# An eight-head and two sixteen-head attentions: outputs computed transposed from 32-column stationary v, scores over 64-row slices, and new instruction orders

## The chip, the cores and the metric

The kernel runs on one core of a Trainium2 chip. The metric is the device time of one execution in microseconds (us), compared as the median of several runs. The engines are named as in the profile: PE (matrix multiply) with PEld (its weight load), DVE (vector), ACT (scalar and activation functions), POOL (GpSimd) and SP (which issues the transfers).

## The reference

A batch of 32 sequences of 256 positions with 256 features goes through two layers. Cut to what matters:

```python
# layer 0, on x seen as (., 512, 256) or on 32 x 256 rows alike; H = 16 heads of 16
h1 = ln(x);  x = attn(h1, h1, a1...) + x            # "a": self attention, 256 keys
h2 = ln(x);  x = attn(h2, context, a2...) + x       # "x": cross attention, 77 keys
h3 = ln(x);  a, g = split(h3 @ ff_w1 + ff_b1);  x = (a * gelu(g)) @ ff_w2 + ff_b2 + x   # "b", "c"
def attn(...):   # q, k, v rounded to 8-bit steps, the softmax rounded to steps of 1/255
    sim = einsum('bhid,bhjd->bhij', fq(q), fq(k)) * DH ** -0.5
    out = einsum('bhij,bhjd->bhid', fq(softmax(sim)), fq(v));  return out @ wo + bo
# layer 1; 8 heads of 32
x = x + mha(ln(x), ln(context))                     # "y": cross attention in fp32, 77 keys
U = (ln(x) @ W_in.T + b_in) @ Bmat                  # "d"
s_t = silu(s_{t-1} @ A.T) + u_t                     # a scan over the 256 positions
out = x + states @ Cmat + mod
```

## The kernel before

The 32 sequences are worked on in 16 pairs (512 rows: four tiles t of 128 rows). One pair goes through the stages n (first layer norm and q, k, v), a, x, b, c, y and d; the stages of five pairs are interleaved in one round of a software pipeline (`LEAD` says which pair a stage works on). Rounds -1 to 3 and 15 to 18 are written out and only partly filled; rounds 4 to 14 are a hardware loop with one body. After the rounds come the scan (255 dependent steps) and a closing stage.

What sets the order of the work is four lists written out by hand, `PE_ORDER`, `ACT_ORDER`, `DVE_ORDER` and `POOL_ORDER`: each names the steps of one round on one engine. Engines run their list strictly in order and wait on semaphores at the start of a step. `PE_BANKS` gives each dense product one of two PSUM banks (`bankG`); a step waits until the last reader of its bank is done. Scores go to `bankS` (two halves), the turned probabilities to `bankT` (one), the attention outputs to `bankO` (one).

An attention in steps. For a, a group g is 4 heads of one tile t (16 groups): `a_scores:g` (PE) > `a_max:g` (DVE, row maxima) > `a_exp:g` (ACT, four exponentials with their sums) > `a_factor:g` (DVE) > `a_probs:g` (POOL, rounds the probabilities) > `a_probs_turn:g` (PE, transposes) > `a_probs_T:g` (DVE, into `pt_s`) > `a_attend:g` (PE, into `bankO`). For x a cell v is 8 heads of a tile (8 cells, `x_...` likewise, `x_factor` summing on DVE). For y the scores are 8 heads of a tile (4 steps `y_scores:t`), `y_max`, `y_exp`, `y_sum`, then `y_probs_turn` and `y_attend` with 4 heads each (8 steps).

In this kernel an attend has the probabilities as the stationary operand and 16 (a, x) or 32 (y) columns of v as the moving one, so that `bankO` holds positions by features. What follows for each tile is a copy out of `bankO` (`a_out`, `x_out` on ACT; `y_out` on DVE, which also divides by the softmax sum), two 128x128 transposes (`a_oturn`, `x_oturn`, `y_oturn` on PE), a second copy (`a_out_T`, `x_out_T`, `y_out_T` on ACT) and the output projection (`a_oproj`, `x_oproj`, `y_oproj` on PE), whose result DVE adds to x (`a_res`, `x_res`, `y_res`). Scores of x and y multiply all 128 rows of q by a k that POOL has masked to one head per column block (`a_mask`, `b_mask`); scores of a already use 32-row slices.

Of the lines in the rows below: L1179 is `a_scores`, L1192 `a_probs_turn`, L1206 `a_attend`, L1263 and L1292 `x_scores` and `x_attend`, L1353 and L1385 `y_scores` and `y_attend`, L1092 any fp32 transpose, L1097, L1104 and L1116 projections, L1309 `b_gate` and `b_up`, L1332 `c_down`, L1401 `d_drive` (a 64-column stationary), L890 and L908 `a_max` and `a_probs_T`, L635 `a_exp`. An fp32 product is recorded as two instructions.

Of the kernel before, what the change touches and what calls it, by code (L numbers as in the profile page):

```python
# [47 lines left out]
FIRST_INTS = [0, 1, 2, 4, 6, 7, 8, 9, 10, 11]  # L48
N_PROJECTIONS, N_INTS = 10, 12
# [5 lines left out]
def steps_of(text):  # L55
# [17 lines left out]
    c_turn:0 a_attend:7 c_turn:1 a_probs_turn:8 a_oproj:0 a_scores:13 a_oturn:1 a_attend:8 a_probs_turn:9
    b_gate:0 a_scores:14 a_probs_turn:10 a_oproj:1 b_up:0 c_query3:0 a_probs_turn:11 a_attend:9 a_scores:15
    a_attend:10 c_query3:1 a_probs_turn:12 b_gate:1 y_scores:0 a_attend:11 a_probs_turn:13 a_project:7
    y_scores:1 a_probs_turn:14 a_attend:12 a_attend:13 y_scores:2 b_gate:2 a_probs_turn:15 b_up:1 a_oturn:2
    y_probs_turn:0 a_attend:14 a_attend:15 a_oproj:2 y_probs_turn:1 a_oturn:3 y_scores:3 y_attend:0
    y_probs_turn:2 a_oproj:3 y_attend:1 y_probs_turn:3 b_gate:3 y_attend:2 y_oturn:0 y_probs_turn:4 y_attend:3
    b_up:2 a_turn:0 y_attend:4 a_turn:1 y_probs_turn:5 y_oproj:0 a_project:8 a_project:9 b_gate:4 y_oturn:1
    y_probs_turn:6 x_scores:0 y_attend:5 x_scores:1 y_probs_turn:7 b_up:3 y_oproj:1 x_scores:2 b_gate:5 b_gate:6  # L80
    x_scores:3 y_attend:6 y_oturn:2 b_gate:7 y_oproj:2 y_attend:7 x_scores:4 b_up:4 x_scores:5 x_probs_turn:0
    b_key3 n_turn:0 x_probs_turn:1 x_attend:0 n_turn:1 y_oturn:3 x_probs_turn:2 x_attend:1 n_project:0
    n_project:1 x_oturn:0 x_probs_turn:3 x_scores:6 x_attend:2 b_up:5 y_oproj:3 x_attend:3 x_scores:7
    x_probs_turn:4 n_project:2 x_oproj:0 x_probs_turn:5 n_project:3 n_project:4 b_up:6 n_project:5 b_up:7
    x_oturn:1 x_attend:4 x_probs_turn:6 x_attend:5 x_oproj:1 x_oturn:2 x_probs_turn:7 x_oproj:2 x_attend:6
    x_attend:7 x_oturn:3 b_value3 x_oproj:3
# [4 lines left out]
    1010110110 1010101010 1001001001 1010101010 1010100101 0100110101 010100010  # L91
# [1407 lines left out]
```

## Time and profile before

| what | value |
|---|---|
| median of 3 runs | 2676.66 us (2674.26 to 2679.39) |
| the profiled execution | 2671.8 us, span 2670.0 us |
| PE matmul busy | 2367.7 us, 89% of the span |
| PE weight load busy | 1563.8 us, 59% |
| DVE / ACT / POOL busy | 1940.7 (73%) / 1497.6 (56%) / 1149.3 us (43%) |
| mean granted PE clock | 0.939 |

The span falls into four parts: loading and the first rounds up to 616 us, ten further rounds to 2050 us, the last rounds to 2450 us, and the scan with the closing stage. Busy times of PE are modelled (each matmul's record goes on after the next has begun), so the distance between the starts of two blocks is the better measure of what a block costs, where nothing is waited for.

### The profile page before, as it was taken

What the parts mean: (1) busy time and instruction counts of PE and PEld (TensorE: products, weight loads), DVE (VectorE), ACT (ScalarE), POOL (GpSimd) and SP (SyncE); (2) the same over time, 40 slices, a digit from 0 to 9 for tenths busy, and PEclk for the clock granted to TensorE, in tenths of its full rate; (3) what the DMA queues carried; (4) which work ended last, traced back from release to release, by engine and by line L of the source; (5) the groups of instructions that cost most, each with busy time, mean ns of one, the idle gap of its engine ahead of it and who ended that gap; (6) DMA issues with size and microseconds to landing.
All of it is one profiled execution on the core that took longest, in us unless ns stands there. A gap on an engine that the chain in (4) does not pass through costs nothing.

```text
span 2670.0 us, 50023 instructions
## 1 busy us (share of the span) xinstructions
PE 2367.7 (89%) x15050; PEld 1563.8 (59%) x15067; DVE 1940.7 (73%) x4516; ACT 1497.6 (56%) x3645; POOL 1149.3 (43%) x1767
## 2 busy tenths in 40 slices
PE   4668899999999898989899999989898989887997
PEld 3444666566666565656566566666565666554554
DVE  3787879887888888888878887888888887522012
ACT  2556665756574757566575757574757575323320
POOL 1555545454463636454545455363635454210000
PEclk9678999999999899999899998999999999998996
DMA  5000000000000000000000000000000000000024
GB/s 160 1 3 1 4 1 19 1 19 1 17 4 4 17 3 18 1 20 1 20 1 20 1 20 1 4 17 4 17 1 20 1 12 1 8 8 17 8 89 148
DMA packets 45640, 47.96 MB, mean 18 GB/s; under 512 B 5067, under 2 KB 44971, under 8 KB 45099
## 3 DMA queue, kind: packets, MB, share of 16 engines
q1 hardware_dynamic: 45355, 44.47, 5.4%
q8 instruction: 141, 2.31, 0.4%
q14 instruction: 144, 1.18, 0.2%
HBM read 27.68 MB, written 16.78 MB: 17 GB/s over the span
## 4 chain that ended last, share of the span: by engine, by line
PE 71%; DVE 15%; issue 7%; ACT 4%; POOL 1%; SPq 1%; DMA 1%; DVEq 1%; ACTq 0%; POOLq 0%
PE bankG L1309 14%; PE bankG L1097 10%; PE bankG L1332 8%; PE bankG L1116 6%; DVE nmA L890 4%; PE bankG L1104 4%; PE bankO L1385 4%; PE bankG L1092 3%; PE bankT L1192 3%; PE bankT L1433 3%; PE bankS L1449 2%; PE bankS L1353 2%; ACT p_s L635 2%; PE bankT L1277 2%; PE bankT L1092 2%
## 5 line engine op out<-in xcount | busy, mean ns | idle before, releaser
L635 ACT ACTIVATE p_s<-bankS,biA,scale 128x256 f32<-128x256 f32 x1024 | 563.4, 563 | 179.1 <-DVE biA L893 164.8
L529 POOL TENSOR_SCALAR pq_s<-p_s,rA 128x256 f16<-128x256 f32 x1024 | 496.0, 484 | 381.6 <-DVE rA L899 279.8
L1309 PE MATMUL bankG<-hB,w_s 128*128 128x512 f32 x1024 | 493.7, 605 | 13.0 <-DVE gates L994 5.4
L890 DVE TENSOR_REDUCE nmA<-bankS 128x4 f32<-128x1024 f32 x256 | 311.1, 1215 | 49.6 <-PE bankS L1179 49.1
L545 POOL TENSOR_TENSOR pm<-p_s,r 128x616 f32<-128x616 f32 x128 | 157.2, 1228 | 414.0 <-DVE r L965 408.4
L1309 PEld LDWEIGHTS bankG<-hB,w_s 128*128 128x128 f32 x1024 | 181.2, 190 | 173.4 <-issue 131.4
L1332 PE MATMUL bankG<-w_s,gates 128*128 128x256 f32 x1024 | 261.5, 404 | 0.8 <-DVE v L987 0.8
L1192 PE MATMUL bankT<-ident,pq_s 128*128 128x128 f16 x2048 | 173.6, 233 | 78.8 <-DVE pt_s L908 73.7
L618 ACT ACTIVATE rawA<-bankG,round_s,inv_step 128x512 f32<-128x512 f32 (+2 forms) x160 | 121.4, 759 | 206.4 <-PE bankG L1097 138.4
L1192 PEld LDWEIGHTS bankT<-ident,pq_s 128*128 128x128 f16 x2048 | 137.3, 104 | 151.2 <-DVE pt_s L908 67.4
L1332 PEld LDWEIGHTS bankG<-w_s,gates 128*128 128x128 f32 x1024 | 195.9, 200 | 39.7 <-issue 13.5
L635 ACT ACTIVATION_READ_ACCUMULATOR p_s<-bankS,biA,scale 128x1 f32 x1024 | 208.2, 203 | 0.0
L908 DVE TENSOR_SCALAR pt_s<-bankT 128x1024 bf16<-128x1024 f16 x256 | 175.1, 684 | 43.7 <-PE bankT L1192 24.3
L943 DVE TENSOR_REDUCE mx<-bankS 128x8 f32<-128x616 f32 x192 | 152.1, 792 | 74.6 <-PE bankS L1353 51.8
L488 POOL TENSOR_TENSOR xr<-xr,rows_s 128x256 f32 (+1 forms) x256 | 183.5, 735 | 13.5 <-DVE xnB L772 5.7
L1097 PE MATMUL bankG<-hA,wsq_s 128*128 128x512 f32 x384 | 182.1, 611 | 5.7 <-ACT hA L580 3.8
L1086 DVE TENSOR_TENSOR xr<-bankG,xr 128x256 f32 x64 | 25.8, 422 | 199.8 <-PE bankG L1444 195.3
L946 DVE TENSOR_TENSOR p_s<-bankS,mx 128x308 f32<-128x308 f32 x384 | 165.9, 474 | 6.6
L1179 PE MATMUL bankS<-kA,qA 32*128 32x512 bf16 x512 | 108.6, 424 | 63.2 <-ACT p_s L635 45.6
L1116 PE MATMUL bankG<-wsq_s,oTA 128*128 128x256 f32 x512 | 145.2, 408 | 6.9 <-ACT hC L580 3.8
L1385 PEld LDWEIGHTS bankO<-v,p3T 77*128 77x128 f32 x1024 | 130.1, 192 | 14.1 <-issue 7.9
L667 ACT ACTIVATE p_s<-p_s,scale 128x616 f32<-128x616 f32 x128 | 101.6, 805 | 60.5 <-DVE p_s L946 60.2
(159 smaller groups left out, 4663.5 us busy)
## 6 DMA issues: line engine op xcount, KB each, us to landing
xr<-in_x SPq DMA_DIRECT2D x16, 512.0 KB, 3.9
out<-xr SPq DMA_DIRECT2D x16, 512.0 KB, 2.9
xr<-out SPq DMA_DIRECT2D x32, 256.0 KB, 2.7
out<-xr SPq DMA_DIRECT2D x32, 256.0 KB, 2.2
wsq_s<-in_wsq SPq DMA_DIRECT2D x4, 768.0 KB, 9.8
cx<-in_ctx SPq DMA_DIRECT2D x16, 154.0 KB
w_s<-in_w SPq DMA_DIRECT2D x1, 2048.0 KB, 13.3
w_s<-in_w SPq DMA_DIRECT2D x1, 1024.0 KB, 13.4
```

The lines of the kernel that those rows point to most:

```text
L488: pool.tensor_tensor(xi, xi, rows_s[:, row], ALU.add).then_inc(xb[ln].sem, 1)
L529: pool.tensor_scalar(pq1[:, g % 2, h], p1[:, g % 3, h], rA[:, g, h:h + 1], SHIFT, ALU.mult, ALU.add).then_inc(a_q.sem, 1)
L635: act.activation(p1[:, g % 3, h], bankS[:, 2 * (g % 2) + h // 2, h % 2 * T:(h % 2 + 1) * T], ACT.Exp, bias=biA[:, g, h:h + 1], scale=scale ...
L890: dve.tensor_reduce(nmA[:, g], bankS[:, half:half + 2].rearrange("p n (h m) -> p (n h) m", h=2), AX, ALU.max, negate=True).then_inc(a_mx.s ...
L908: dve.tensor_scalar(pt_s[:, g % 2], bankT16, -SHIFT, 255.0, ALU.add, ALU.min).then_inc(a_pt.sem, 1)
L946: ins = dve.tensor_tensor(p2[:, slot, 4 * e:4 * e + 4], banks[:, e], mx[:, n, 4 * e:4 * e + 4].unsqueeze(2).to_broadcast([P, 4, M]), ALU.s ...
L1097: mm = pe.matmul(bank[:, 0:n], wsq_s[:, w, s, c * P:(c + 1) * P], h[:, s, 0:n], start=(s == 0), stop=(s == NC - 1))
L1116: mm = pe.matmul(bankG[:, G.bank[name, t], 0:D], oT[:, s * P:(s + 1) * P], wsq_s[:, w, s, :], start=(s == 0), stop=(s == NC - 1))
L1192: mm = pe.transpose(bankT16[:, at:at + P], pq1[:, g % 2, h, s * P:(s + 1) * P], ident16[:])
L1309: mm = pe.matmul(bankG[:, G.bank[name, f]], w1_s[:, s, at:at + P], hB[:, s, :], start=(s == 0), stop=(s == NC - 1))
L1332: mm = pe.matmul(bank[:, t * D:(t + 1) * D], gates[:, f, (2 * h + t) * P:(2 * h + t + 1) * P], w2_s[:, f, :], start=(f == 0 and t == 0), s ...
L1385: mm = pe.matmul(bankO[:, at:at + DH1], p3T[:, w % 2, h], v3[:, t // 2, at:at + DH1], start=True, stop=True)
```

## The change

The attends of a, x and y swap their operands: 32 columns of v are stationary, 128 columns of turned probabilities move, and the result stands in `bankO` already transposed, 32 features on 32 partitions. For a and x, whose heads have 16 features, v is kept in two copies with every other head zero (`vA`, `v2`, cleared once at the start), and the two copies are accumulated. The output transposes and the second copies are gone: `a_out`, `x_out` and `y_out` (now on ACT) write `oTA` and `oTB` directly. The softmax division of y moves ahead of the transposes as a new POOL step, `y_norm`. `x_scores` and `y_scores` use 64-row slices, with half the masked columns. The clipping of v becomes two instructions for each of three projections. All four orders and the banks are new.

```diff
-                for h in range(HEADS):
-                    at = (HEADS * hq + h) * 16
+                c, at = hq // 2, 128 * (hq // 2) + 64 * (hq % 2)
+                for e in range(2):
                     for s in range(2):
-                        mm = pe.matmul(bankO[:, at:at + 16], pt_s[:, g % 2, (2 * h + s) * P:(2 * h + s + 1) * P],
-                                       vA[:, 2 * (t // 2) + s, at:at + 16], start=(s == 0), stop=(s == 1))
+                        for u in range(2):
+                            r = 64 * (hq % 2) + 32 * u
+                            mm = pe.matmul(bankO[r:r + 32, c * P:(c + 1) * P],
+                                           vA[:, e, 2 * (t // 2) + s, at + 32 * u:at + 32 * u + 32],
+                                           pt_s[:, g % 2, (2 * (2 * u + e) + s) * P:(2 * (2 * u + e) + s + 1) * P],
+                                           start=(e == 0 and s == 0), stop=(e == 1 and s == 1))
                 mm.then_inc(a_av.sem, 1)
...
-            def a_oturn(i, t):
-                G.wait_free(pe, "a_oturn", t, i)
-                pe.wait_ge(*a_o.at(i, t))
-                out_turn("a_oturn", t, i, oA)
-
             def a_oproj(i, t):
-                G.wait_free(pe, "a_oproj", t, i, [("a_oturn", t, i)])
+                G.wait_free(pe, "a_oproj", t, i)
+                pe.wait_ge(*a_o.at(i, t))
                 out_project("a_oproj", t, i, oTA, A1O)
...
-                    mm = pe.matmul(bankS[:, 2 * (v % 2) + n, 0:4 * M], q2[:, c, t * P:(t + 1) * P],
-                                   k2[:, c, t // 2, 4 * n:4 * n + 4].rearrange("p h m -> p (h m)"),
+                    mm = pe.matmul(bankS[:, 2 * (v % 2) + n, 0:4 * M], q2[64 * n:64 * n + 64, c, t * P:(t + 1) * P],
+                                   k2[64 * n:64 * n + 64, c, t // 2].rearrange("p h m -> p (h m)"),
...
-                for h in range(8):
-                    at = (8 * c + h) * 16
-                    mm = pe.matmul(bankO[:, at:at + 16], pt2[:, v % 2, h], v2[:, t // 2, at:at + 16],
-                                   start=True, stop=True)
+                for e in range(2):
+                    for u in range(4):
+                        at = c * P + 32 * u
+                        mm = pe.matmul(bankO[32 * u:32 * u + 32, c * P:(c + 1) * P], v2[:, e, t // 2, at:at + 32],
+                                       pt2[:, v % 2, 2 * u + e], start=(e == 0), stop=(e == 1))
...
                 for c in range(NC):
-                    mm = pe.matmul(bankS[:, 2 * (t % 2) + c, 0:4 * M], q3[:, c, t * P:(t + 1) * P],
-                                   k3[:, c, t // 2].rearrange("p h m -> p (h m)"), start=True, stop=True)
+                    for n in range(2):
+                        mm = pe.matmul(bankS[:, 2 * (t % 2) + n, c * 2 * M:(c + 1) * 2 * M],
+                                       q3[64 * n:64 * n + 64, c, t * P:(t + 1) * P],
+                                       k3[64 * n:64 * n + 64, c, t // 2].rearrange("p e m -> p (e m)"),
+                                       start=True, stop=True)
...
-                pe.wait_ge(*y_e.at(j, t))
+                pe.wait_ge(*y_n.at(j, t))
...
-                    at = (4 * c + h) * DH1
-                    mm = pe.matmul(bankO[:, at:at + DH1], p3T[:, w % 2, h], v3[:, t // 2, at:at + DH1],
-                                   start=True, stop=True)
+                    at = c * P + h * DH1
+                    mm = pe.matmul(bankO[h * DH1:(h + 1) * DH1, c * P:(c + 1) * P], v3[:, t // 2, at:at + DH1],
+                                   p3T[:, w % 2, h], start=True, stop=True)
...
+            def y_norm(j, t):
+                pool.wait_ge(*y_rc.at(j, t))
+                p3 = p2[:, (t + 1) % 3]
+                pool.tensor_tensor(p3, p3, rc3[:, t].unsqueeze(2).to_broadcast([P, 8, M]), ALU.mult).then_inc(y_n.sem, 1)
...
-            def y_out_T(j, t):
+            def y_out(j, t):
+                act.wait_ge(*y_av.at(j, 2 * t + 1))
                 if t:
                     act.wait_ge(*G.full("y_oproj", t - 1, j))
-                    settle(act)
                 elif not (known(j) and j == 0):
                     act.wait_ge(*G.full("y_oproj", NT - 1, j - 1))
-                    settle(act)
-                act.wait_ge(*G.full("y_oturn", t, j))
-                act.activation(oTB[:], bankG[:, G.bank["y_oturn", t], 0:D],
-                               ACT.Identity).then_inc(G.read("y_oturn", t, j)[0], 1)
+                act.activation(oTB[:], bankO[:, 0:D], ACT.Identity).then_inc(y_o.sem, 1)
...
 PE_ORDER = steps_of("""
-    a_scores:0 c_down:0 a_scores:1 c_down:1 c_down:2 a_scores:2 c_down:3 a_context_turn a_scores:3
+    a_scores:0 a_scores:1 c_down:0 c_down:1 a_scores:2 c_down:2 a_context_turn a_scores:3 a_probs_turn:0
...
 PE_BANKS = """
-    1010110110 1010101010 1001001001 1010101010 1010100101 0100110101 010100010
+    1001111011 0110101010 1011101010 1010101010 1010101010 1010010
```

What the new orders do is shown at two places of the loop's body, as the built program has it. The first is PE at the start of a round, before: `a_scores` (L1179, two matmuls each) between `c_down` (L1332); register and ISA rows only set up waits.

```order
L1179 MATMUL bankS<-kA,qA 128x512 x2
L193 ISA x2
L1332 MATMUL bankG<-w_s,gates 128x256 x4
L1179 MATMUL bankS<-kA,qA 128x512 x2
L193 REGISTER_ALU
L1332 MATMUL bankG<-w_s,gates 128x256 x4
L193 REGISTER_ALU
L1332 MATMUL bankG<-w_s,gates 128x256 x4
L1176 ISA
L1179 MATMUL bankS<-kA,qA 128x512 x2
```

The same place in the changed kernel, where L1150 is `a_scores` and L1300 `c_down`:

```order
L1150 MATMUL bankS<-kA,qA 128x512 x4
L191 ISA x2
L1300 MATMUL bankG<-w_s,gates 128x256 x4
L191 REGISTER_ALU x2
L1300 MATMUL bankG<-w_s,gates 128x256 x4
L1147 ISA
L1150 MATMUL bankS<-kA,qA 128x512 x2
```

The scores of groups 0 and 1 now stand together, and those of group 2 stand behind two `c_down` steps where they stood behind three and another score step.

The second place is PE at the end of the round, before: `x_attend` (L1292), `x_probs_turn` (L1277), `x_oturn` (L1092), `b_value3` (L1104) and `x_oproj` (L1116).

```order
L1277 MATMUL bankT<-ident,pq_s 77x128 x8
L193 REGISTER_ALU
L1116 MATMUL bankG<-wsq_s,oTA 128x256 x2
L1292 MATMUL bankO<-v,pt_s 128x16 x16
L193 REGISTER_ALU
L1092 MATMUL bankG<-const_s,oA 128x128 x2
L193 REGISTER_ALU x2
L1104 MATMUL bankG<-wsq_s,cnT 77x256 x4
L193 REGISTER_ALU
L1116 MATMUL bankG<-wsq_s,oTA 128x256 x2
```

In the changed kernel (L1264 `x_attend`, L1248 `x_probs_turn`, L1087 `x_oproj`, L1081 here `n_project:5`, the last of the q, k, v projections):

```order
L1264 MATMUL bankO<-pt_s,v 32x128 x8
L1246 REGISTER_ALU
L1248 MATMUL bankT<-ident,pq_s 77x128 x8
L191 REGISTER_ALU
L1087 MATMUL bankG<-wsq_s,oTA 128x256 x2
L1264 MATMUL bankO<-pt_s,v 32x128 x16
L191 REGISTER_ALU
L1081 MATMUL bankG<-wsq_s,hA 128x256 x4
L191 REGISTER_ALU
L1087 MATMUL bankG<-wsq_s,oTA 128x256 x2
```

The transposes of the outputs are gone, the attends write 32 partitions by 128 columns, and a projection of v has moved between the last attends and the last output projection.

## Rows read from the trace of the kernel before

**Rows 1.** One line's instructions: `d_drive_out` in the loop, once a round (first and last start).

```profile
L737 ACTq FUSED_REGOPS  x11: 51/51/51, 615.3 to 2049.5; - x11
```

**Rows 2.** Windows of one round: length, busy us and instructions by engine, granted PE clock, DMA.

```profile
1148.00:1209.00 61.00, 52.15 (x364) 34.29 (x365) 52.70 (x130) 47.86 (x145) 38.36 (x70) 0.92 0.06 19
1209.00:1290.00 81.00, 79.96 (x513) 54.62 (x511) 66.11 (x147) 42.58 (x68) 33.42 (x40) 1.00 0.01 3
```

**Rows 3.** Timeline of PE: start, us, line, form, count; scores between attends of a.

```profile
1203.79 0.61 PE L1192 MATMUL bankT<-ident,pq_s 128*128 128x128 f16 x8
1204.24 0.35 PE L1206 MATMUL bankO<-vA,pt_s 128*128 128x16 bf16 x8
1204.52 0.39 PE L1179 MATMUL bankS<-kA,qA 32*128 32x512 bf16 x2
1204.84 0.36 PE L1206 MATMUL bankO<-vA,pt_s 128*128 128x16 bf16 x8
1205.05 1.96 PE L1097 MATMUL bankG<-hC,wsq_s 128*128 128x512 f32 x4
```

**Rows 4.** Timeline of PE: a product with a 64-column stationary, and what follows.

```profile
1473.55 1.02 PE L1401 MATMUL bankG<-hC,wdrive 128*64 128x512 f32 x2
1474.50 0.62 PE L1192 MATMUL bankT<-ident,pq_s 128*128 128x128 f16 x8
```

**Rows 5.** Timeline of PE: output transposes, turns of y, scores of x, attend of y.

```profile
1240.59 0.38 PE L1092 MATMUL bankG<-const_s,oB 128*128 128x128 f32 x2
1240.81 0.60 PE L1092 MATMUL bankT<-const_s,p_s 128*77 128x128 f32 x4
1241.25 0.43 PE L1263 MATMUL bankS<-k,q 128*128 128x308 bf16 x2
1241.51 0.97 PE L1385 MATMUL bankO<-v,p3T 77*128 77x32 f32 x8
1242.32 0.43 PE L1263 MATMUL bankS<-k,q 128*128 128x308 bf16 x2
```

**Rows 6.** Timeline of PE: scores of y, attend of x, each with what follows.

```profile
1212.50 1.20 PE L1353 MATMUL bankS<-k,q 128*128 128x308 f32 x4
1213.53 0.61 PE L1192 MATMUL bankT<-ident,pq_s 128*128 128x128 f16 x8
...
1269.20 0.35 PE L1292 MATMUL bankO<-v,pt_s 77*128 77x16 bf16 x8
1269.41 0.42 PE L1263 MATMUL bankS<-k,q 128*128 128x308 bf16 x2
```

**Rows 7.** Timeline at a round's start, PE and then DVE.

```profile
1148.31 0.39 PE L1179 MATMUL bankS<-kA,qA 32*128 32x512 bf16 x2 [1.80 <-issue]
1156.12 0.39 PE L1179 MATMUL bankS<-kA,qA 32*128 32x512 bf16 x2
...
1156.55 1.23 DVE L890 TENSOR_REDUCE nmA<-bankS 128x4 f32<-128x1024 f32 x1 [1.94 <-PE bankS L1179]
```

**Rows 8.** Waits, 1148 to 1209 us: who for whom, us in total, times, longest.

```profile
ACT p_s L635 <- DVE biA L893: 12.1, 7, 6.0
```

**Rows 9.** Timeline of PE at the end of that round.

```profile
1287.04 0.41 PE L1092 MATMUL bankG<-const_s,oA 128*128 128x128 f32 x2 [0.66 <-ACT oA L672]
```

**Rows 10.** Groups of instructions by form, whole span: busy us, mean ns, idle before.

```profile
L545 POOL TENSOR_TENSOR pm<-p_s,r 128x616 f32<-128x616 f32 x128 | 157.2, 1228 | 414.0 <-DVE r L965 408.4
L635 ACT ACTIVATE p_s<-bankS,biA,scale 128x256 f32<-128x256 f32 x1024 | 563.4, 563 | 179.1 <-DVE biA L893 164.8 <-POOL pq_s L529 13.8
L704 ACT ACT_TABLE_LOAD x62 | 79.5, 1283 | 1.1
L879 DVE TENSOR_SCALAR kA<-clipA,const_s 128x512 bf16<-128x512 bf16 x64 | 20.1, 356 | 1.1
L1028 DVE TENSOR_TENSOR oB<-bankO,rc 128x256 f32<-128x256 f32 x64 | 26.4, 412 | 10.6 <-PE bankO L1385 9.6 <-issue 1.0
L678 ACT ACTIVATE oTA<-bankG 128x256 f32<-128x256 f32 x64 | 24.5, 383 | 58.4 <-PE bankG L1092 58.4
```

More of the change, by code:

```diff
@@ L73 @@
[L73 to L86, printed above, removed]
+    a_scores:0 a_scores:1 c_down:0 c_down:1 a_scores:2 c_down:2 a_context_turn a_scores:3 a_probs_turn:0
+    c_down:3 a_scores:4 c_down:4 a_scores:5 d_turn5:0 a_probs_turn:1 a_scores:6 a_attend:0 a_attend:1
@@ new lines @@
+    a_probs_turn:2 d_turn5:1 c_down:5 a_probs_turn:3 a_scores:7 c_down:6 a_scores:8 a_attend:2 d_drive
+    a_attend:3 a_probs_turn:4 a_scores:9 c_down:7 a_oproj:0 a_probs_turn:5 a_attend:4 a_scores:10 a_project:6
+    b_turn:0 a_scores:11 a_probs_turn:6 a_attend:5 b_turn:1 a_probs_turn:7 a_attend:6 b_context a_scores:12
+    a_probs_turn:8 a_attend:7 c_turn:0 a_scores:13 a_oproj:1 a_attend:8 a_probs_turn:9 c_turn:1 a_attend:9
+    a_probs_turn:10 a_scores:14 c_query3:0 a_probs_turn:11 c_query3:1 a_scores:15 a_attend:10 a_attend:11
@@ new lines @@
+    a_probs_turn:12 b_gate:0 y_scores:0 b_up:0 a_probs_turn:13 y_scores:1 y_scores:2 a_probs_turn:14 b_gate:1
+    b_key3 a_attend:12 b_gate:2 a_attend:13 a_probs_turn:15 b_gate:3 a_attend:14 a_attend:15 a_oproj:2
+    y_probs_turn:0 y_scores:3 a_oproj:3 y_attend:0 y_probs_turn:1 a_project:7 y_probs_turn:2 y_attend:1 b_gate:4
+    y_probs_turn:3 y_attend:2 a_turn:0 a_turn:1 y_probs_turn:4 y_attend:3 y_oproj:0 a_project:8 a_project:9
+    y_probs_turn:5 b_up:1 y_probs_turn:6 x_scores:0 y_attend:4 x_scores:1 n_turn:0 y_oproj:1 y_probs_turn:7
@@ new lines @@
+    n_turn:1 y_attend:5 x_scores:2 b_gate:5 x_scores:3 b_up:2 b_up:3 y_oproj:2 y_attend:6 x_scores:4 b_gate:6
+    x_probs_turn:0 b_up:4 x_scores:5 y_attend:7 n_project:0 n_project:1 b_gate:7 x_probs_turn:1 b_up:5
+    x_probs_turn:2 x_attend:0 x_attend:1 n_project:2 x_scores:6 x_probs_turn:3 n_project:3 x_scores:7 x_attend:2
+    x_probs_turn:4 x_attend:3 n_project:4 y_oproj:3 x_probs_turn:5 x_oproj:0 b_up:6 x_attend:4 b_up:7
+    x_probs_turn:6 b_value3 x_oproj:1 x_attend:5 x_probs_turn:7 x_oproj:2 x_attend:6 x_attend:7 n_project:5
@@ L1105, in project @@
                 return mm
-            def out_turn(name, t, j, src):
-                for c in range(NC):
-                    mm = turn(bankG[:, G.bank[name, t], c * P:(c + 1) * P], src[:, c * P:(c + 1) * P], P)
-                mm.then_inc(G.full(name, t, j)[0], 1)
             def out_project(name, t, j, oT, w):
@@ L1424, in _ @@
                 n_turn=n_turn, a_turn=a_turn, b_turn=b_turn, c_turn=c_turn, d_turn5=d_turn5, n_project=n_project,
[L1425 removed]
+                a_project=a_project, a_scores=a_scores, a_probs_turn=a_probs_turn, a_attend=a_attend,
                 a_oproj=a_oproj, a_context_turn=a_context_turn, b_context=b_context, b_key3=b_key3, b_value3=b_value3,
[L1427 removed]
+                x_scores=x_scores, x_probs_turn=x_probs_turn, x_attend=x_attend, x_oproj=x_oproj,
                 b_gate=b_gate, b_up=b_up, c_down=c_down, c_query3=c_query3, y_scores=y_scores,
[L1429 removed]
+                y_probs_turn=y_probs_turn, y_attend=y_attend, y_oproj=y_oproj, d_drive=d_drive))
             def stream():
```

195 lines of the change are left out of this document (81 added, 114 removed).

## The prediction

> **What bounds the kernel now.** I read first how the work repeats: `d_drive_out` runs once per round, and its starts [rows 1] lie (2049.5 - 615.3)/10 = 143.4 us apart. All 16 pairs go once through every stage, so a change of a round counts 16 times (the rounds at both ends hold parts of the same work), and the scan and the closing stage, which the diff leaves alone, not at all. Then I cut one round in two at the place where PE stops waiting [rows 2]. From 1209 to 1290 us PE is busy 79.96 of 81 us at clock 1.00: PE's work is the bound there, and every PE microsecond added or removed counts. From 1148 to 1209 us PE is busy 52.15 of 61 us, DVE 52.70, and the granted clock is 0.92: the chains of the a attention bound it (scores, maximum, exponentials, probabilities, back to PE). PE's gaps there are 8.9 us; of these 1.8 is the loop's own turn [rows 7], marked issue, which stays. In the same stretch ACT waits 12.1 us for the bias that follows `a_max` [rows 8]. So the kernel is PE-bound for 57% of a round and bound by chains over DVE and ACT for 43%, and the change must be priced in both.
>
> **PE's work, by distances between starts.** Eight f16 transposes of 128 columns take 1204.24 - 1203.79 = 0.45 [rows 3], so 128 two-byte columns stream in 0.056 us. Four fp32 transposes take 0.44 [rows 5]: 0.109 for one fp32 pass of 128 columns. Eight attends take 0.21 [rows 3, 6], 0.026 each, for 16 columns that would stream in 0.007: they are bound by loading 128 columns of weights.
>
> The new attends load 32 columns and stream 128. Whether matmuls on different column groups overlap is the large unknown, since no row has two column tiles. The nearest row is `a_scores` [rows 3]: two 512-column matmuls on different 32-row slices take 0.32 where one after the other would stream 2 x 0.225 = 0.45, so row slices do overlap. I price both cases, overlap / one after another, in us per round:
> - `a_attend`, 16 blocks of 8 matmuls on two column groups: 0.225 / 0.45 for 0.20: +0.4 / +4.0.
> - `x_attend`, 8 blocks on four groups: 0.11 / 0.45 for 0.20: -0.7 / +2.0.
> - `y_attend`, 8 blocks of four fp32 products of two passes: five pass times staggered, 0.545, or eight, 0.87, for 1242.32 - 1241.51 = 0.81 [rows 5]: -2.1 / +0.5.
> - the 12 output transposes of 0.22 [rows 5]: -2.6.
> - `x_scores`, 8 blocks: two matmuls of 308 columns took 0.26 [rows 5]; now two of 308 on separate 64-row slices, 0.135 if they overlap as the 32-row ones do: -1.0, at the other end 0.
> - `y_scores`, 4 blocks: 1.03 [rows 6]; eight passes of half the columns (0.13), in pairs, some five pass times, 0.65: -1.5, at the other end 0.
> - Changes between the full array and a part of it. `a_scores` takes 0.32 where its columns stream in 0.225, 0.095 over, and the attends ahead of it take 0.28 where those behind take 0.21, 0.07 over [rows 3]. `d_drive`, with 64 columns, takes 0.95 for two passes that stream in 0.87 [rows 4], 0.08 over. So 0.07 to 0.095 for a change, and I take the upper. Counting them in the loop's order gives 34 before (16 score blocks in and out, `d_drive`) and 96 now (60 partial blocks, some adjacent): 62 more, +5.9 (+4.3 at 0.07). No row shows a 32-column block.
> - At such a change a first weight load may stand uncovered, one or two of 0.026: 62 x 0.026 to 62 x 0.052, +1.6 to +3.2; I take the middle, +2.4.
>
> Sum: +0.8 where column groups overlap, +9.7 where they don't but row slices do, +12.2 where nothing does. I take overlap, because row slices, the nearest case, overlap.
>
> The Trainium skill, "TensorE: Matmul & The Clock Gate", Part 3 on packing small matmuls, gives three column tiles of 32 with 512 columns as 2.38 times as fast as one after another. By it the sum would be near the +0.8; no row here shows it, and its columns were 512, not 128.
>
> **The waits.** Before, `a_scores:0` starts at 1148.31 and `a_scores:2`, behind three `c_down`, at 1156.12 [rows 7]: 7.8 us. DVE waits 1.94 for it. Now scores 0 and 1 stand together and score 2 behind two `c_down`. Score 2 needs its half of `bankS`, free when the exponentials of group 0 end: scores to maximum about 0.5, maximum with bias about 1.5 (the maximum is 1.23 [rows 7]), four exponentials of 0.563, 2.3 [rows 10]: about 4.3 to 4.5 us after `a_scores:0`. That is 3.3 us sooner. What it is worth lies between the freed 1.94 of DVE and those 3.4. At the round's end the wait of 0.66 before an output transpose [rows 9] goes with the transpose, and `n_project:5` stands before the last projection. Late next is `x_out:2`: between `x_attend:5`, which fills `bankO`, and `x_oproj:2`, which reads the copy, there are only eight transposes (0.45), and the copy takes some 0.38 [rows 10] plus two handovers: about 0.4 of new wait. Together between -1.5 and -3.4; I take **-2.2 us per round**.
>
> **Other engines.** DVE loses four `y_out` of 0.412 and gains three clips of at most 0.356 [rows 10], about -0.6. ACT loses 12 second copies of 0.383 and gains four `y_out` of the same shape, -3.1; its order swaps functions oftener, 12 table loads a round where there were 8, 4 x 1.283 = +5.1 [rows 10], hidden in the second stretch, where ACT is busy 42.58 of 81 [rows 2]; uncovered, all 5.1 would count. POOL gains four `y_norm` (a multiply of 616 elements takes 1.228 [rows 10]) and halves its masks; it has 48 us free in the second stretch. `y_norm` lengthens the chain from `y_scores:0` to `y_probs_turn:0` to an estimated 10 us, and the new order puts some 14 us of PE work between; without that cover it would be 1.2 a tile, 5 a round. The two memsets lie under the loading at the start. Fewer output steps mean 57 uses of `bankG` instead of 69, which can only loosen waits.
>
> **The forecast.** +0.8 - 2.2 = -1.4 per round, x 16 = -22 us: 2671.8 becomes 2650 in a profiled execution. The median lies 4.9 above that execution, so **2655 us**. Less than 0.2%, 5.3 us, can't be told from no change here.
>
> **Rivals.**
> - *The first stretch gains more.* The whole 3.4 of waits, and with a steadier PE part of the clock: 0.92 of 61 us leaves up to 4.9 us, of which some 1.9: 0.8 - 3.4 - 1.9 = -4.5 per round, **2605**. For it: gaps and low clock stand in the same stretch. Against: DVE is busy 52.70 of 61 there, so it caps what an earlier score gains.
> - *The waits fall only by what PE gains in work*, 0.8: **2677**.
> - *The waits do not fall.* The table loads, `x_out:2` or bank waits eat what score 2 brings: +0.8 to +1.8 per round, 13 to 29 us: **2690 to 2706**. It decides from 1.4 us of new waits per round, 27% of the table loads.
> - *Weights of column tiles load in the open.* Before, loads lie under matmuls. If in a partial block each must wait for the matmul ahead, 8 x 24 loads of a and x at 0.025 add 4.8: -1.4 + 4.8 = +3.4 per round, **2731**. For it: nothing here shows a load under a column tile; against: `a_scores` loads at most one per slice and tells nothing either way. The Trainium skill, same page and part, has a load overlap matmuls in flight only when the row group differs; these column tiles have the same rows. The trace's full-array blocks go against the rule as a general one: eight loads and matmuls in 0.21 [rows 3].
> - *Column groups run one after another.* +9.7 - 2.2 = +7.5, less some 1.4 that falls into gaps of the first stretch: +6 per round, **2773**. It decides from a fifth of the 8.9 us between the two sums. The transposed attends then stream eight times the columns for no gain.
>
> **How the numbers follow.** Chances: forecast 0.37 (its own range 2635, with waits at -3.4, to 2671, with waits at -1.2); more gained 0.18; same 0.08; waits don't fall 0.13; loads in the open 0.10; one after another 0.14. Faster is 0.37 + 0.18 = 0.55, same 0.08, slower 0.13 + 0.10 + 0.14 = 0.37. The range, 2590 to 2740, takes in all but the last case and a little of the first rival's lower edge.
>
> **What would show it.** An `x_attend` block should start some 0.2 us before its successor (0.11 plus a change), with its matmuls' starts in groups of four; 0.45 or more shows one after another, starts 0.08 apart show open loads. `a_attend` should take about 0.32, `y_attend` 0.65 and `y_scores` 0.75, changes included. `a_scores:2` should start within 5 us of `a_scores:0`. The second stretch should still have PE without waits, and be about as long as before. The prediction is wrong if a change to 32 columns costs far from 0.1 (0.05 more on 96 changes is 4.8 us a round, which alone turns the sign), if column groups don't overlap, or if DVE, busy 86% of the first stretch, keeps `a_scores` from starting sooner.

## The result and the profile after

The changed kernel takes 2575.42 us (median of 4 runs, 2571.43 to 2578.2) where the kernel before takes 2675.47 in the same session: ratio 0.9626, 95% interval 0.961 to 0.9641, about 100 us faster. The forecast had the sign, but its gain of 22 us is less than a quarter of the measured one, and the time lies below the range.

The profiled execution has a span of 2576.4 us. Busy times of the page, which answer to the table of before:

```profile
PE 2294.0 (89%) x14939; PEld 1370.9 (53%) x14939; DVE 1937.7 (75%) x4500; ACT 1532.3 (59%) x3577; POOL 1177.4 (46%) x1833
```

PE's matmuls are busy 73.7 us less, which is 4.6 per pair of sequences. DVE lost 3 us, ACT and POOL gained 35 and 28. `d_drive_out` again gives the length of a round [rows 1]:

```profile
L721 ACTq FUSED_REGOPS  x11: 51/51/51, 585.5 to 1953.5; - x11
```

(1953.5 - 585.5)/10 = 136.8 us, 6.6 less than before. Windows over nine whole rounds of each kernel, first before, then after (length, then busy us and instructions of PE, PEld, DVE, ACT, POOL, the granted clock, DMA):

```profile
717.80:2009.60 1291.80, 1190.46 (x7886) 803.36 (x7886) 1073.09 (x2498) 814.72 (x1908) 646.26 (x990) 0.96 0.03 10
```

```profile
695.60:1927.40 1231.80, 1135.07 (x7812) 689.21 (x7812) 1073.33 (x2485) 837.28 (x1872) 661.80 (x1026) 0.97 0.04 11
```

The nine rounds are 60.0 us shorter: PE is busy 55.4 less (6.2 per round), its gaps fell from 101.3 to 96.7 (0.5 per round). So the time came out of PE's busy time, not out of the sum of its waits. One round cut as in [rows 2]:

```profile
1244.00:1305.00 61.00, 53.27 (x405) 34.81 (x402) 54.90 (x138) 47.28 (x146) 38.28 (x71) 0.94 0.07 22
1305.00:1380.00 75.00, 72.38 (x464) 41.29 (x462) 63.30 (x138) 45.83 (x62) 35.43 (x43) 1.00 0.01 2
```

The first stretch still has gaps and a lowered clock: 7.7 us of gaps here, 8.9 in the round of [rows 2]. The rest of the round, which PE nearly fills, is where it got shorter, although its gaps there are 2.6 us for 1.0.

What became cheaper is read from PE's timeline, block by block: each block's price is the distance to the start of the next line.

```profile
1297.13 0.43 PE L1179 MATMUL bankO<-pt_s,vA 128*32 128x128 bf16 x16
1297.49 0.62 PE L1163 MATMUL bankT<-ident,pq_s 128*128 128x128 f16 x8
...
1302.90 1.32 PE L1323 MATMUL bankS<-k,q 64*128 64x154 f32 x16
1304.15 0.34 PE L1163 MATMUL bankT<-ident,pq_s 128*128 128x128 f16 x3
...
1307.53 0.40 PE L1179 MATMUL bankO<-pt_s,vA 128*32 128x128 bf16 x8
1307.86 0.70 PE L1277 MATMUL bankG<-hB,w_s 128*128 128x512 f32 x1
...
1319.17 0.42 PE L1358 MATMUL bankO<-p3T,v 77*32 77x128 f32 x8
1319.53 0.70 PE L1277 MATMUL bankG<-hB,w_s 128*128 128x512 f32 x1
...
1358.01 0.30 PE L1234 MATMUL bankS<-k,q 64*128 64x308 bf16 x2
1358.25 0.36 PE L1248 MATMUL bankT<-ident,pq_s 128*77 128x128 f16 x3
...
1361.62 0.30 PE L1264 MATMUL bankO<-pt_s,v 77*32 77x128 bf16 x8
1361.85 0.48 PE L1081 MATMUL bankG<-wsq_s,hA 128*128 128x256 f32 x1
```

Each of these prices holds one change of tile mode, PE going back from a slice of its array to the whole. With it one `a_attend` (L1179) takes 0.33, two together 0.36, `y_scores` (L1323) 0.72 alone and 1.25 for two together, `y_attend` (L1358) 0.36, `x_scores` (L1234) 0.24, `x_attend` (L1264) 0.23.

And the start of a round [rows 7]:

```profile
1243.79 0.40 PE L1150 MATMUL bankS<-kA,qA 32*128 32x512 bf16 x4 [1.90 <-issue]
1244.11 3.72 PE L1300 MATMUL bankG<-w_s,gates 128*128 128x256 f32 x16
1248.66 0.39 PE L1150 MATMUL bankS<-kA,qA 32*128 32x512 bf16 x2 [0.83 <-ACT p_s L640]
```

`a_scores` 0 and 1 together take 0.32, as much as one took [rows 3]: their four matmuls stand on four different row slices. `a_scores:2` starts 4.9 us after `a_scores:0`, and now waits for the exponentials itself.

### The profile page after: what moved, and what is told of

Read it like the earlier page. It is cut to its first block, busy times and chain, and to the rows that moved or that the text cites. A ratio compares the mean times of both kernels' runs of the same rounds, so it can differ in the third digit from the quotient of the medians.

```text
span 2576.4 us, 48953 instructions
## 1 busy us (share of the span) xinstructions
PE 2294.0 (89%) x14939; PEld 1370.9 (53%) x14939; DVE 1937.7 (75%) x4500; ACT 1532.3 (59%) x3577; POOL 1177.4 (46%) x1833
## 3 DMA queue, kind: packets, MB, share of 16 engines
q14 instruction: 152, 1.25, 0.2%
## 4 chain that ended last, share of the span: by engine, by line
PE 46%; DVE 25%; issue 15%; POOL 8%; ACT 4%; SPq 1%; DVEq 1%; DMA 0%; POOLq 0%; ACTq 0%
PE bankG L1277 12%; PE bankG L1074 7%; DVE nmA L878 6%; PE bankG L1087 4%; PE bankT L1402 3%; DVE xnA L756 3%; PE bankT L1163 3%; PE bankS L1418 3%; POOL pq_s L527 2%; PE bankG L1069 2%; ACT p_s L640 2%; PE bankG L1300 2%; DVE xnB L756 2%; DVE pt_s L896 2%; PE bankG L1412 2%
## 5 line engine op out<-in xcount | busy, mean ns | idle before, releaser
L1277 PE MATMUL bankG<-hB,w_s 128*128 128x512 f32 x1024 | 497.8, 612 | 2.3 <-DVE gates L982 0.6
L1277 PEld LDWEIGHTS bankG<-hB,w_s 128*128 128x128 f32 x1024 | 178.1, 191 | 165.1 <-issue 138.1
L1300 PE MATMUL bankG<-w_s,gates 128*128 128x256 f32 x1024 | 255.7, 398 | 0.8 <-DVE v L975 0.8
L1300 PEld LDWEIGHTS bankG<-w_s,gates 128*128 128x128 f32 x1024 | 192.4, 196 | 42.8 <-issue 17.9
L1087 PE MATMUL bankG<-wsq_s,oTA 128*128 128x256 f32 x512 | 157.3, 435 | 9.5 <-ACT hC L585 7.0
L566 POOL TENSOR_TENSOR p_s<-p_s,rc 128x616 f32<-128x616 f32 x64 | 80.8, 1262 | 182.8 <-DVE rc L1007 182.8
L1150 PE MATMUL bankS<-kA,qA 32*128 32x512 bf16 x512 | 100.5, 414 | 48.4 <-ACT p_s L640 28.6
L691 ACT ACTIVATE gates<-bankG,cols_s 128x512 f32<-128x512 f32 x128 | 88.0, 687 | 93.0 <-PE bankG L1277 92.1
## 6 DMA issues: line engine op xcount, KB each, us to landing
w_s<-in_w SPq DMA_DIRECT2D x1, 1024.0 KB, 13.7
```

The source lines that it names most:

```text
L1087: mm = pe.matmul(bankG[:, G.bank[name, t], 0:D], oT[:, s * P:(s + 1) * P], wsq_s[:, w, s, :], start=(s == 0), stop=(s == NC - 1))
L1277: mm = pe.matmul(bankG[:, G.bank[name, f]], w1_s[:, s, at:at + P], hB[:, s, :], start=(s == 0), stop=(s == NC - 1))
L1300: mm = pe.matmul(bank[:, t * D:(t + 1) * D], gates[:, f, (2 * h + t) * P:(2 * h + t + 1) * P], w2_s[:, f, :], start=(f == 0 and t == 0), s ...
```

## The experiments

Ratios are to the kernel before on the same chip. The changed kernel has 0.9626 in its own runs and 0.9644 (0.9627 to 0.9662) as a control:

> The changed kernel once more, on the chip of the three kernels sent with it: a ratio of 0.961 to 0.964 to the kernel before.

A few thousandths between kernels that ran on different chips therefore tell nothing.

**Does the overlap hang on the listed order?**

```diff
-                for e in range(2):
-                    for s in range(2):
-                        for u in range(2):
+                for u in range(2):
+                    for e in range(2):
+                        for s in range(2):
```

> The changed kernel with the loop over the column groups outermost in a_attend and x_attend, so that the matmuls of one column group are listed one behind the other. Theory A (PE starts matmuls out of the listed order, so that column groups overlap however they are listed): blocks as now, a_attend 0.225 and x_attend 0.11 us, time within 8 us of 2575. Theory B (PE keeps the listed order, and the overlap hangs on neighbours in the list lying on different groups): a_attend about 0.39 (seven stream times of 0.056), x_attend about 0.28 (five), so +2.6 and +1.4 us per round, of which part lies in gaps: 2600 to 2635 us.

Measured 2572.67 us, ratio 0.9657 (0.9636 to 0.9678). Its blocks in the timeline, `a_attend` and `x_attend` with what follows:

```profile
1300.19 0.41 PE L1179 MATMUL bankO<-pt_s,vA 128*32 128x128 bf16 x8
1300.53 0.70 PE L1277 MATMUL bankG<-hB,w_s 128*128 128x512 f32 x1
...
1354.34 0.30 PE L1264 MATMUL bankO<-pt_s,v 77*32 77x128 bf16 x8
1354.57 0.48 PE L1081 MATMUL bankG<-wsq_s,hA 128*128 128x256 f32 x1
```

0.34 and 0.23, within 0.01 of the blocks with groups alternating. Theory A: listed order does not matter within a block of a or x (y was not tried); a matmul of another column group starts ahead of one that stands earlier in the list. The single starts in the trace show it: the eight matmuls of this `a_attend` start in four pairs, 14 ns apart within a pair and some 60 ns from pair to pair, although the list has all four of one group first.

**What is the overlap worth?**

```diff
-                    mm = pe.matmul(bankO[h * DH1:(h + 1) * DH1, c * P:(c + 1) * P], v3[:, t // 2, at:at + DH1],
+                    mm = pe.matmul(bankO[0:32, h * P:(h + 1) * P], v3[:, t // 2, at:at + DH1],
```

and the like for a and x, whose loops have the groups outermost as above; `bankO` is cleared once at the start.

> The changed kernel with every attend of a, x and y written to column group 0 (side by side in the bank), so that no two of them can overlap; the outputs then no longer stand where the copies read them, the amount of work is the same. If the gain is the overlap of column groups: a_attend 0.45 for 0.225, x_attend 0.45 for 0.11, y_attend 0.87 for 0.26, +11 us per round, of which 9 on the path: +140 us (100 to 180), about 2715, slower than the kernel before. If the orders made the gain and the attends' own cost matters little: under +40 us, still faster than before.

Measured 2685.0 us, ratio 1.0074 (1.0051 to 1.0098): 4.5% above the changed kernel and slower than the kernel before. `a_attend` and `y_attend`:

```profile
1356.18 0.62 PE L1180 MATMUL bankO<-pt_s,vA 128*32 128x128 bf16 x8
1356.73 0.70 PE L1278 MATMUL bankG<-hB,w_s 128*128 128x512 f32 x1
...
1369.54 1.06 PE L1359 MATMUL bankO<-p3T,v 77*32 77x128 f32 x8
1370.53 0.70 PE L1278 MATMUL bankG<-hB,w_s 128*128 128x512 f32 x1
```

0.55 for 0.33 and 0.99 for 0.36. So matmuls of one column group do run one after another, and the overlap of the groups is worth 112 us against the kernel of the last experiment on the same chip. The prediction had 118 us between its two cases (2655 and 2773). That these agree is luck: by their distances the blocks cost nearly 12 us more per round, not 8.9, and only 7 of them show in the time, as PE's gaps shrink (the rows at the end of this text). The rival's condition, that the groups do not overlap, did not hold.

**What is y's part?**

```diff
-                    mm = pe.matmul(bankO[h * DH1:(h + 1) * DH1, c * P:(c + 1) * P], v3[:, t // 2, at:at + DH1],
-                                   p3T[:, w % 2, h], start=True, stop=True)
+                    mm = pe.matmul(bankO[:, at:at + DH1], p3T[:, w % 2, h], v3[:, t // 2, at:at + DH1],
+                                   start=True, stop=True)
```

> The changed kernel with y_attend as before (the probabilities stationary, 32 columns of v moving), without the turn that would then be needed, so the y outputs are laid out wrong. Theory A (the largest part of the gain is the y blocks, 0.26 for 0.81 us): +4.4 us per round, less 11 changes of tile mode, -1.15: +3.2 us, all where PE never waits: +52 us (40 to 62), about 2627. Theory B (the orders made the gain): under +25 us.

Measured 2630.24 us, ratio 0.984 (0.9825 to 0.9855): 0.020 to 0.021 above the changed kernel, 52 to 57 us. Theory A, with its number: the `y_attend` blocks, without the turns that the old layout needs behind them, are more than half of the whole gain.

**What is a's part?**

```diff
+                for h in range(HEADS):
+                    at = (HEADS * hq + h) * 16
+                    for s in range(2):
+                        mm = pe.matmul(bankO[:, at:at + 16], pt_s[:, g % 2, (2 * h + s) * P:(2 * h + s + 1) * P],
+                                       vA[:, h % 2, 2 * (t // 2) + s, at:at + 16], start=(s == 0), stop=(s == 1))
```

> The changed kernel with a_attend as before (the probabilities stationary, 16 columns of v moving), without the turn that would then be needed, so the a outputs are laid out wrong. PE's account: eight matmuls 0.20 us for 0.225, and 20 changes of tile mode fewer, at 0.105: -1.9 us per round. If the stretch in which most of them lie is set by the chains: 0 to -12 us; if PE work counts there in full: -30 us.

Measured 2570.69 us, ratio 0.9615 (0.96 to 0.9631), within what can be told from the changed kernel. In nine rounds PE is busy 1121.9 us, 10.9 less than in the control (whose row stands in the next experiment), and its gaps are 108.9 us, 12.2 more: what PE saves there, in the first stretch above all, comes back as waits. So the swap of a's operands by itself makes no measurable part of the gain (what the missing turns of a are worth was not tried).

**The start of the round.**

```diff
-    a_scores:0 a_scores:1 c_down:0 c_down:1 a_scores:2 c_down:2 a_context_turn a_scores:3 a_probs_turn:0
+    a_scores:0 c_down:0 a_scores:1 c_down:1 c_down:2 a_scores:2 a_context_turn a_scores:3 a_probs_turn:0
```

> The changed kernel with the start of the round on PE as before: scores 0, a c_down, scores 1, two c_down, scores 2. If the waits that fell are those of this place: scores 2 start 1 to 3 us later, +1 to +3 us per round, +16 to +50 us: 2590 to 2625. If the first stretch is set by DVE whatever the scores do: within 8 us of 2575.

Measured 2612.06 us, ratio 0.9785 (0.9755 to 0.9814): +38 to +42 us. `a_scores:2` starts 6.2 us after `a_scores:0`, 1.3 later than in the changed kernel. But the sum of PE's waits did not grow. Nine rounds of the control, and of this kernel:

```profile
693.70:1923.20 1229.50, 1132.77 (x7812) 687.65 (x7812) 1072.46 (x2483) 837.46 (x1872) 662.28 (x1026) 0.97 0.04 11
```

```profile
701.70:1960.90 1259.20, 1167.23 (x7812) 708.37 (x7812) 1072.04 (x2485) 839.24 (x1872) 665.45 (x1026) 0.94 0.03 10
```

With the same 7812 instructions PE is busy 34.5 us longer at a granted clock of 0.94 for 0.97, while its gaps are 92.0 for 96.7 us, not longer. An estimate from these rows: 0.03 of the 1259 us is 38 us, so in this execution the clock accounts for the loss. The time was right, and the reason of the first theory, a later `a_scores:2` as such, was not.

One single wait did grow. `a_probs_turn:0` waits for the probabilities from POOL 2.0 to 2.5 us in every round of this kernel, at most 1.6 in the control, and in the trace the clock falls to the lower of its two levels during this wait or right behind it in all nine rounds, in the control in three. At the turn of the loop it falls in six rounds for two. That these waits bring the clock down is not shown by a kernel that changes them alone, and the clock is not all: two of this kernel's five executions have the mean clock of the changed kernel (0.933 and 0.934) and still take 2599 and 2600 us.

**x_scores on the full array.**

```diff
-                    mm = pe.matmul(bankS[:, 2 * (v % 2) + n, 0:4 * M], q2[64 * n:64 * n + 64, c, t * P:(t + 1) * P],
+                    mm = pe.matmul(bankS[:, 2 * (v % 2) + n, 0:4 * M], q2[:, c, t * P:(t + 1) * P],
```

> The changed kernel with x_scores on the full array as before (eight column blocks in the mask again). Theory A (a change of tile mode costs about 0.105 us on PE): streams cost 8 x 0.13 = +1.0 us per round, ten changes fewer -1.05: within 8 us of 2575. Theory B (row slices are a gain without a price): +1.0 us per round, +17 us: about 2592. POOL does 2.3 us more a round for the masks, in time that it has.

Measured 2580.77 us, ratio 0.9696 (0.9671 to 0.9722), 8 us above the kernel with the column groups outermost on the same chip; the two intervals overlap. In nine rounds PE is busy 1140.1 us here and 1140.9 there, with gaps of 97.0 and 91.0. So full array and row slices cost PE the same, as theory A had it, and what there is of a loss is waiting. **y_norm left out** (its four steps struck from POOL's order):

> The changed kernel with y_norm left out, so y is not divided by its softmax sums. Prediction's reading (the chain over y_norm is covered by PE work): within 8 us of the changed kernel. Other reading (it is on the path): 1.2 us a tile, up to 5 us a round: -20 to -80 us.

Measured 2560.65 us, ratio 0.9592 (0.9577 to 0.9608): 14 us below the control beside it, between the two readings. One group of the timeline, the turns of a's second layer norm, shows a part of both; control, `x_scores` full, no `y_norm` (busy, mean ns, idle before and who ended it):

```profile
L1069 PE MATMUL bankG<-const_s,xnA 128*128 128x128 f32 x256 | 38.4, 284 | 13.9 <-DVE xnA L756 13.0 <-ACT hB L585 0.9
```

```profile
L1069 PE MATMUL bankG<-const_s,xnA 128*128 128x128 f32 x256 | 37.6, 280 | 22.2 <-DVE xnA L756 21.3 <-ACT hB L585 0.9
```

```profile
L1068 PE MATMUL bankG<-const_s,xnA 128*128 128x128 f32 x256 | 38.0, 282 | 8.9 <-DVE xnA L755 8.1 <-ACT hB L584 0.9
```

PE waits there for `a_norm` on DVE, and that for `a_rstd`, which stands on POOL behind `a_mask:2` and `y_norm:1`. Longer masks add 8.3 us of wait, a missing `y_norm` takes 5.0 away. Nine rounds without `y_norm`:

```profile
692.00:1918.60 1226.60, 1146.42 (x7812) 697.20 (x7812) 1056.05 (x2486) 837.26 (x1872) 620.60 (x990) 0.96 0.04 11
```

All gaps together are 80.2 us for 96.7 in the control, but PE is busy 13.7 longer at a clock of 0.96 for 0.97, so these rounds are only 2.9 us shorter; 8.3 lie behind them, nearly all in the last rounds. The chain through y itself was covered in these rounds, where PE never waits for `y_norm` in the control; what stands behind `y_norm` on POOL was not. Why PE ran at a lower clock with shorter waits stays open.

**The old orders with the new arithmetic.** The four lists of before without the steps that are gone, `y_norm` and four others placed where their readers allow:

> The arithmetic of the changed kernel in the orders of the kernel before, without the steps that are gone; y_norm, y_out, two y_sum and one y_oproj stand where the steps that need them allow. Theory A (PE's work fell by 4.8 us per round, the waits by 2): nearly all of the work's part and none of the waits': -4.2 us per round, -67 us against the kernel before: about 2608 (2590 to 2625). Theory B (the orders made the gain): 2645 or more.

Measured 2794.47 us, ratio 1.0457 (1.0441 to 1.0473): neither theory, 4.6% slower than before. The longest waits of PE (who for whom, us, times, longest):

```profile
PE bankT L1068 <- POOL p_s L565: 76.0, 32, 4.0
PE bankT L1162 <- DVE pt_s L895: 66.6, 54, 2.3
PE bankS L1149 <- ACT p_s L639: 43.2, 44, 5.1
PE bankG L1299 <- DVE v L974: 29.1, 11, 3.1
```

The first is `y_probs_turn` waiting for `y_norm`: without PE work between, the division costs what it was feared to. The next kernel takes that away (`y_probs_turn` waits for `y_exp`, `oTB` has two halves):

```diff
-                pe.wait_ge(*y_n.at(j, t))
+                pe.wait_ge(*y_e.at(j, t))
...
-                act.activation(oTB[:], bankO[:, 0:D], ACT.Identity).then_inc(y_o.sem, 1)
+                act.activation(oTB[:, t % 2], bankO[:, 0:D], ACT.Identity).then_inc(y_o.sem, 1)
```

> The arithmetic of the changed kernel in the orders of the kernel before, word for word but for the steps that are gone, with y freed of what the change ties it to: the division of y is left out, and the transposed outputs of y have two buffers. Theory A (the work of PE counts, and the waits of the old orders in the new arithmetic were those of y_norm and of the one buffer): -4 us per round against the kernel before: 2590 to 2630. Theory B (old orders don't fit the new arithmetic in other places either): 2680 or more, and then the trace shows the place.

Measured 2656.79 us, ratio 0.9959 (0.9945 to 0.9973), between the theories. A round's start in it:

```profile
1285.62 0.39 PE L1148 MATMUL bankS<-kA,qA 32*128 32x512 bf16 x2 [2.19 <-issue]
1288.67 3.48 PE L1298 MATMUL bankG<-w_s,gates 128*128 128x256 f32 x8 [2.66 <-DVE v L973]
1292.09 0.39 PE L1148 MATMUL bankS<-kA,qA 32*128 32x512 bf16 x2
```

PE comes to the round's turn earlier by what its blocks save, and then `c_down:0` waits 2.66 us for `b_value3`'s reader, the second step of DVE's round, which has not yet turned. And the eight matmuls that follow take 3.42 us, at a granted clock of 0.55, where sixteen took 3.72 in the round shown of the changed kernel. Moving `b_value3` ahead on PE, behind `x_attend:5`, and its reader on DVE ahead of `x_probs_T:7`, with the banks that this shifts (the cut is DVE's first line):

```diff
-    b_stats:0 b_value3_out' d_mean a_max:0 x_res:3' b_stats:1 a_max:1 d_norm:0 a_factor:0 a_max:2 c_add:0 d_norm:1
+    b_stats:0 d_mean a_max:0 x_res:3' b_stats:1 a_max:1 d_norm:0 a_factor:0 a_max:2 c_add:0 d_norm:1 a_max:3
```

> The kernel of e8 (the new arithmetic in the old orders, the division of y left out, two buffers for the outputs of y) with b_value3 and its reader on DVE moved ahead of the last output steps of the round, so that the first c_down of a round no longer waits for the second step of DVE's next round. Theory A (the work saved in the second stretch comes back as this one wait, 2.7 us in e8's trace): -2.5 to -3 us per round against e8, about -45 us: ratio to the kernel before 0.977 (0.972 to 0.985), which is what PE's smaller work alone should give. Theory B (DVE is late at the turn of the loop and the wait only moves to the next scores): within 10 us of e8, ratio 0.992 to 1.0.

Measured 2633.09 us, ratio 0.9827 (0.9804 to 0.985). Theory A, with 35 us for the one wait where 45 were expected. So cheaper blocks in the old orders, with this step moved and the division left out, bring 46 us. The new orders, also without the division, bring 109 (0.9592, above), so 63 of these hang on the orders, and the division takes 14 back. The old start of the round, which costs 38 to 42 us in the new orders, is one part of the old ones; the others were not taken apart.

**Could more blocks stand together?**

```diff
-    x_probs_turn:4 x_attend:3 n_project:4 y_oproj:3 x_probs_turn:5 x_oproj:0 b_up:6 x_attend:4 b_up:7
-    x_probs_turn:6 b_value3 x_oproj:1 x_attend:5 x_probs_turn:7 x_oproj:2 x_attend:6 x_attend:7 n_project:5
+    x_attend:3 x_probs_turn:4 n_project:4 y_oproj:3 x_probs_turn:5 x_oproj:0 b_up:6 b_up:7 x_attend:4
+    x_attend:5 x_probs_turn:6 x_oproj:1 x_probs_turn:7 b_value3 x_oproj:2 x_attend:6 x_attend:7 n_project:5
```

> The changed kernel with seven steps moved on PE so that partial blocks stand together (a_attend 12 and 13, x_attend 2 and 3, 4 and 5, y_scores 3 and y_attend 0): 89 changes of tile mode for 96, and projections between x_attend 5 and the output step that waits for its copy. If changes of mode cost 0.105 us each and neighbours on other column groups overlap: -0.7 - 0.3 - 0.5 = -1.5 us per round, -24 us (-10 to -30). If these places are covered: within 5 us of the changed kernel.

Measured 2643.56 us, ratio 0.9896 (0.9874 to 0.9918): 67 us slower than the control. One bank and one step of DVE's order moved with them, and `a_attend:12` and `a_oproj:3` as expected above. The end of a round in it:

```profile
1414.03 0.79 PE L1246 MATMUL bankT<-ident,pq_s 128*77 128x128 f16 x8 [2.18 <-DVE pt_s L960]
1414.69 3.46 PE L1079 MATMUL bankG<-wsq_s,cnT 128*77 128x256 f32 x8
1417.98 1.03 PE L1085 MATMUL bankG<-wsq_s,oTA 128*128 128x256 f32 x4
...
1424.29 0.40 PE L1148 MATMUL bankS<-kA,qA 32*128 32x512 bf16 x4 [2.16 <-issue]
1424.62 5.38 PE L1298 MATMUL bankG<-w_s,gates 128*128 128x256 f32 x16
```

```profile
1410.00:1424.00 14.00, 9.95 (x77) 6.91 (x76) 7.83 (x18) 1.73 (x3) 3.78 (x5) 0.88 0.02 5
1424.00:1431.00 7.00, 6.71 (x25) 5.02 (x26) 5.88 (x19) 3.49 (x13) 1.60 (x2) 0.76 0.09 27
```

`x_probs_turn:7` now comes before DVE has read `bankT`, and waits 2.18 us. `b_value3`, which takes 1.74 in the changed kernel, takes 3.29 here, and the sixteen `c_down` matmuls after the turn are recorded with 5.38 for the 3.72 above: the clock is 0.88 and 0.76 in these stretches. In the trace the clock falls around the end of this wait in all nine rounds, and never at this place in the control. So a new wait of 2 us came with some 1.6 more of slower matmuls behind it. Whether merging alone pays is not told by this kernel.

## Why the prediction was wrong in its size

- **What bounds the kernel** was read rightly. PE's work counts in the stretch that it fills (y put back was expected to cost 52 us, and 52 to 57 came), and not in the first one (a put back changes nothing). But the second stretch did not stay free of waits, as the prediction had it: 2.6 us of gaps.
- **PE's work, the sum +0.8, is the step that failed.** It measured about -4.8: the typical distances of all blocks of a round, waits left out, add up to so much less than before (4.2 to 5.0 by the shortest distance of each block in nine rounds). So the sign of the forecast was right for another reason: there it came from the waits, here from PE's work. The signs of the terms for a and x and the change of mode were right: 0.23 to 0.24 for `x_attend` and `x_scores` with a change, forecast 0.205 and 0.23, so a change costs about 0.105, forecast 0.095. Four terms were mis-sized:
  - `y_attend`, 0.545 forecast as "five pass times staggered", is 0.26 (0.36 less the change). The four fp32 products run side by side: in the trace four of the eight records start within 0.02 us and the other four 0.13 us later, so a block takes little more than two pass times of 0.109. Eight blocks: -2.3 us per round more than forecast, the largest miss.
  - The first loads, +2.4, do not show: each block is explained by its streams and one change.
  - `y_scores`, forecast 0.65 without changes, are 0.62 alone and 0.57 each in the pair: -0.2.
  - Blocks that stand next to each other on other slices were priced singly. Two `a_attend` take 0.36 where two streams of 0.225 and one change make 0.55, `a_scores` 0 and 1 take 0.32 for 0.55: -0.8, with three such pairs of `a_attend`.

  With 62 changes at 0.01 more, +0.6, that is -5.1 of the -5.6 that lie between +0.8 and -4.8.
- **The waits, -2.2,** were taken from a right picture (`a_scores:2` starts at 4.9 us), but the gaps fell by only 0.5 us per round. The waits that the picture is about fell by more than forecast: those of a's scores for the exponentials and of a's turns for DVE went from 57.0 us in nine rounds to 22.8, -3.8 per round. Others, which the forecast left out, took their place: a's turns now wait 11.6 us for POOL, where they waited nothing, the turns of the layer norms and the projection of the context 30.4 for DVE, where 6.3 were waited, and `x_probs_turn` 4.7.
- **The clock.** What else a round gained, 6.7 - 4.8 - 0.5 = 1.4, lies in busy time beyond the blocks' own prices, and the granted clock rose from 0.96 to 0.97 over nine rounds. An estimate from the trace: the clock stands at its lower level, half the upper, for 92 us of the nine rounds before and 72 after, which is 10 us of work, 1.1 per round. The rival "the first stretch gains more" had a share of the clock, 1.9; most of that part came.
- **The one new wait that was forecast.** The wait for `x_out:2`, 0.4 a round, hardly came: 0.7 us in the whole span (the last entry of the row, `oTA` written on L666).

```profile
L1087 PE MATMUL bankG<-wsq_s,oTA 128*128 128x256 f32 x512 | 157.3, 435 | 9.5 <-ACT hC L585 7.0 <-ACT oTA L650 1.4 <-ACT oTA L666 0.7
```

- **Other engines**: `y_norm` was costed at nothing and costs 14 us, in the loop by way of what stands behind it on POOL, and for more than half of it in the last rounds.
- **The rivals**: column groups one after another would have ended slower, as worked out, but by 0.7% (20 us), not by 96: other terms were cheaper than forecast there too, and PE's gaps are only 70 us in nine rounds of that kernel, at a clock of 0.99 (the last rows below). Loads in the open did not come: sixteen `a_attend` matmuls, each with its own load, take 0.36 us on the same rows. The Trainium skill, "TensorE: Matmul & The Clock Gate", Part 3, says that loads overlap matmuls in flight only when the row group differs, though its paragraph on the mechanism also names loads into the background weight buffer; here they overlap with the same rows, and the measurement decides. The same part's factor of 2.38 for three column tiles agrees in kind: four groups of `x_attend` need 0.12 (two neighbours start that far apart: 16 matmuls take 0.34 with the change) where one group needs eight streams of 0.056, 0.45, as the one-group kernel shows (`a_attend` 0.55 with the change).

In sum -4.8 - 0.5 - 1.4 = -6.7 per round, x 16 = -107, and 100 came; the rounds at both ends, partly filled, gain less.

## What to carry to other kernels

Price a block of small matmuls by the slices of the array that it can use at once: products on different slices run side by side (in a and x however they are listed), the two passes of one fp32 product one after the other, and neighbouring blocks on other slices nearly for nothing; only the change of tile mode, 0.1 us here, is paid. A gain in PE's work is kept only if the steps that now come too early find their inputs: here more than half of it needed new orders, and waits that nobody had priced took the place of those that the orders removed. And a new wait of two microseconds on PE should be priced with the slower matmuls that may follow it, 1.6 us in the merged kernel, not by its length alone.

## What the runs showed of the hardware that was not expected

- Matmuls start out of the listed order across column groups: with one group's four matmuls listed in a row, `a_attend` takes 0.34, for 0.33 with groups alternating, and its matmuls start in pairs of both groups; in the listed order it would be seven streams of 0.056 and a change, 0.50.
- The same instructions took 34.5 us longer in nine rounds, at 0.94 for 0.97 of the clock, after two pairs of steps were exchanged at the round's start, with no longer gaps in sum. One wait of 1.6 us at most became one of 2.0 to 2.5, and the clock falls with it in every round. In the merged kernel a new wait of 2.2 us does the same. Whether the length of the single wait is the cause was not tried by itself and stays open.
- Fewer gaps and a higher clock do not mean less time: the kernel with all attends on one column group has gaps of 70.0 us for 96.7, a clock of 0.99 for 0.97, and is over 110 us slower. Nine rounds of it:

```profile
719.60:2009.80 1290.20, 1220.23 (x7812) 784.83 (x7812) 1072.83 (x2486) 838.95 (x1872) 661.83 (x1026) 0.99 0.03 10
```
